# Reordering the routing, linear-attention and activation steps inside the visits of a macaron MoE block

### What does this kernel compute?

```python
x = x + 0.5 * ffn(layernorm(x))      # x: 2 x 2048 x 128, float32
x = x + attn(layernorm(x))
x = x + 0.5 * ffn(layernorm(x))

def attn(x):                          # P = 32 features
    q = x @ Wq.T; k = x @ Wk.T; v = x @ Wv.T
    q1 = elu(q @ proj) + 1            # max(q, 0) + exp(min(q, 0))
    k1 = elu(k @ proj) + 1
    kv = einsum('blp,bld->bpd', k1, v)
    return (q1 @ kv) / (sum(q1) + 1e-8)

def ffn(x):                           # 4 experts, 128 -> 512 -> 128, top 1
    e = argmax(x @ Wg + bg)           # per row
    return gelu(x @ W1[e] + b1[e]) @ W2[e] + b2[e]
```

### Which lines change?

It moves steps within and between visits and leaves the computation alone. On ScalarE the exponentials of three groups go from visit 18 to visit 17, the fourth group from visit 1 to the start of visit 2 of the next phase, and the Gelus at the seam of two phases are no longer held back by one visit. On VectorE features go from visit 0 to visit 18 for two groups, `la_z` from visit 1 to 0, and `route_hots` and `route_src` from the head of a visit to its end. On TensorE the row sum is split over visits 0, 1 and 2, `la_fold` goes ahead of `la_q`, and the second half of `inverse` goes behind the first layer. On GpSimd one power operation goes ahead of a gather.

```diff
--- before.py
+++ after.py
@@ -493,7 +493,7 @@
                 attention_pow(0, v)
             for v in range(V):
                 s = V + v
-                if v not in (FIRST1, V - 1):
+                if v < V - 1:
                     attention_pow(1, v)
                 begun(s)
                 if v + NEXT0 < T:
@@ -502,7 +502,7 @@
                     place_tiles(2)
                 if v >= FIRST1:
                     gather_first(1, 0, s, v - FIRST1)
-                if v in (FIRST1, V - 1):
+                if v == V - 1:
                     attention_pow(1, v)
             for v in range(V):
                 s = 2 * V + v
@@ -845,12 +845,6 @@
                         la_gt(o)
                     if 4 <= v < 4 + NG:
                         lb_x2(o, v - 4)
-                r = (0, 1) if ph == 0 else (1, ph - 1)
-                hot_at = HOT0 if ph == 0 else HOT1
-                if ph < B + 1 and v == hot_at + 2:
-                    route_hots(ph + 1)
-                if ph < B and v == hot_at + 4:
-                    route_src(*r)
                 if ph == 0 and v == 0:
                     norm(0, 5)
                 for ahead in norms_of(ph, v):
@@ -871,19 +865,23 @@
                             la_scaled(b, g)
                 if f == 0 and v == 18:
                     la_variance(b, NG - 1)
+                    la_features(b, 0, 2)
                 if ph in (1, 2):
                     if v == 0:
-                        la_features(o, 0, NG - 1)
-                    if v == 1:
+                        la_features(o, 2, 3)
                         la_z(o, 0, NG - 1)
                     if v == 3:
                         la_kv(o)
                 if ph < B + 1:
+                    r = (0, 1) if ph == 0 else (1, ph - 1)
+                    hot_at = HOT0 if ph == 0 else HOT1
                     if v == hot_at:
                         route_hot(*r)
                     if v == hot_at + 1:
                         route_slots(*r)
-                    if ph == 2 and v == hot_at + 3:
+                    if v == hot_at + 2:
+                        route_hots(ph + 1)
+                    if v == hot_at + (3 if ph == 2 else 4):
                         route_src(*r)
                     if v == hot_at + 5:
                         route_visits(*r)
@@ -1080,14 +1078,12 @@
                     if v == 1:
                         side_kq(o, NG - 1)
                     if v == 3:
+                        la_fold(o)
                         la_q(o)
-                        la_fold(o)
                     if 4 <= v < 4 + NG:
                         lb_num(o, v - 4)
                 if ph < B + 1 and v == hot_at + 2:
                     counts(ph + 1)
-                if ph < B and v == hot_at + 4:
-                    inverse(ph + 1, 2, 4)
                 if s + UP_LEAD < 2 * B * V:
                     up(s + UP_LEAD)
                 if (ahead := chunk_ahead(s, UP_LEAD + 1)):
@@ -1097,14 +1093,19 @@
                 if ph < B and v - 1 in TURNS:
                     side_kq(ph, TURNS.index(v - 1))
                 if ph in (1, 2):
+                    if v == 0:
+                        la_sum(o, 0, 2)
                     if v == 1:
-                        la_sum(o, 0, 2)
+                        la_sum(o, 2, 3)
                     if v == 2:
-                        la_sum(o, 2, 4)
+                        la_sum(o, 3, 4)
                     if v == 3:
                         la_kv(o)
-                if ph < B + 1 and v == hot_at + 3:
-                    inverse(ph + 1, 0, 4 if ph == 2 else 2)
+                if ph < B + 1:
+                    if v == hot_at + 3:
+                        inverse(ph + 1, 0, 4 if ph == 2 else 2)
+                    if v == hot_at + 4 and ph < 2:
+                        inverse(ph + 1, 2, 4)
 
 
         @block.scalar
@@ -1193,13 +1194,10 @@
             gelu(2)
             for s in range(2 * B * V):
                 ph, v = divmod(s, V)
+                if ph in (1, 2) and v == 2:
+                    la_exp(ph - 1, 3, 4)
                 for ahead in groups_of(ph, v):
                     copy_in(*ahead)
-                late = ph in (1, 2) and v in (0, 1, 2)
-                if late and v == 1:
-                    la_exp(ph - 1, 3, 4)
-                if late and v > 0:
-                    gelu(s + UP_LEAD - 1)
                 if ph in (1, 2):
                     o = ph - 1
                     if v == 0:
@@ -1208,16 +1206,18 @@
                         la_part(o)
                     if v == 3:
                         la_q(o)
-                if s + UP_LEAD < 2 * B * V and not (late and v < 2):
+                if s + UP_LEAD < 2 * B * V:
                     gelu(s + UP_LEAD)
                 if ph < B and v in TURNS:
                     side_copy(ph * NG + TURNS.index(v))
                 hot_at = HOT0 if ph == 0 else HOT1
                 if ph < B + 1 and v == hot_at + 2:
                     place_lanes(ph + 1)
-                    for g in range(hots_of(ph + 1), NG):
+                    for g in range(hots_of(ph + 1), NG - 1):
                         hots(ph + 1, g)
-                if ph < B and v == 18:
+                if ph < B + 1 and v == hot_at + (2 if hots_of(ph + 1) == NG - 1 else 3):
+                    hots(ph + 1, NG - 1)
+                if ph < B and v == 17:
                     la_exp(ph, 0, 3)
```

### What did one profiled run look like?

How to read it: one execution, slowest core, us unless ns; L and a number is a source line. 1 busy time by engine, 2 the same in 40 slices (tenths; PEclk the granted TensorE clock), 3 DMA queues, 4 the chain that set the end, 5 groups by cost and what they waited for, 6 DMA issues and landing times. The chain is left out here.

```text
span 248.0 us, 6224 instructions
## 1 busy us (share of the span) xinstructions
PE 209.3 (84%) x1696; PEld 194.3 (78%) x1696; DVE 158.6 (64%) x639; ACT 131.0 (53%) x416; POOL 162.9 (66%) x219
## 2 busy tenths in 40 slices
PE   3869794996999989999889997999698288777992
PEld 3859684995999978889788886889597278667992
DVE  2856971489688987798878578797954133433432
ACT  1305263469565579347866639446732264545660
POOL 7311889756658784243257888488888867786674
PEclk9996899799899999999999999999979689999999
DMA  4996469783435444056206743147417645444311
GB/s 112 357 314 167 140 217 321 278 215 120 138 131 188 173 164 146 1 214 259 107 13 247 252 142 124 48 176 295 171 48 249 199 137 172 158 162 169 112 45 42
DMA packets 28454, 41.69 MB, mean 168 GB/s; under 512 B 7795, under 2 KB 14851, under 8 KB 28422
## 3 DMA queue, kind: packets, MB, share of 16 engines
q1 hardware_dynamic: 24448, 34.24, 39.6%
q0 software_dynamic: 3072, 6.82, 10.3%
q10 hardware_dynamic: 902, 0.23, 0.4%
HBM read 9.41 MB, written 6.82 MB: 65 GB/s over the span
## 5 line engine op out<-in xcount | busy, mean ns | idle before, releaser
L1136 ACT ACTIVATE hT<-U,slab 128x128 f32<-128x128 f32 x304 | 86.8, 371 | 66.4 <-PE U L964 49.5
L964 PE MATMUL U<-hT_in,slab 128*128 (+1 forms) x608 | 86.3, 287 | 1.2 <-issue 1.1
L975 PE MATMUL DN<-W,hT 128*128 (+1 forms) x608 | 84.5, 284 | 0.0
L964 PEld LDWEIGHTS U<-hT_in,slab 128*128 128x128 f32 x608 | 77.1, 199 | 3.3 <-issue 2.4
L975 PEld LDWEIGHTS DN<-W,hT 128*128 128x128 f32 x608 | 76.8, 198 | 1.0 <-issue 0.8
L428 POOL DMA_INDIRECT G<-rows,src x64 | 62.8, 982 | 17.9 <-issue 11.1
L732 DVE SCALAR_TENSOR_TENSOR G<-DN,mask,G 128x128 f32 (+1 forms) x76 | 26.5, 348 | 46.2 <-PE DN L975 22.6
L414 POOL MEMSET rest<- 128x512 f32 x72 | 37.8, 524 | 15.3 <-DVE G L732 9.3
L440 POOL DMA_INDIRECT out_dram<-G x32 | 31.7, 991 | 8.1 <-issue 6.7
L955 PE MATMUL TR<-ident,xn 128*128 128x128 f32 x64 | 15.7, 297 | 18.4 <-DVE xn L708 10.4
L708 DVE TENSOR_SCALAR xn<-G 128x128 f32<-128x128 f32 x64 | 26.7, 427 | 6.3 <-DMA G<-rows,src 6.1
(11 more groups left out here) (159 smaller groups left out, 220.2 us busy)
## 6 DMA issues: line engine op xcount, KB each, us to landing
slab<-W SPq DMA_DIRECT2D x76, 322.0 KB
rows<-G SPq DMA_DIRECT2D x8, 288.0 KB, 2.2
rows<-X SPq DMA_DIRECT2D x4, 512.0 KB, 7.5
X<-in_L_attn_x_dram SPq DMA_DIRECT2D x4, 256.0 KB, 6.3
W<-in_L_ffn_W_dram SPq DMA_DIRECT2D x1, 1024.0 KB, 9.5
X<-in_L_attn_x_dram SPq DMA_DIRECT2D x2, 512.0 KB, 8.1
W<-in_L_ffn_W_dram SPq DMA_DIRECT2D x4, 256.0 KB, 5.0
G<-rows,src POOLq DMA_INDIRECT x64, 3.0
```

Source lines behind the costliest of these rows:

```text
L964: i = eng.matmul(U[s % 3][:, c * P:(c + 1) * P], slab[s % NSLAB][:, c * P:(c + 1) * P], hT_in[ph % 2][:, bass.ds(v * P - expert_at[s], P)] ...
L975: i = eng.matmul(DN[s % 2][:, 0:D], hT[s % NHT][:, c * P:(c + 1) * P], W2[:, bass.ds(expert_at[s] + c * NE * D, D)], start=(c == 0 and not ...
L1136: i = eng.activation(hT[s % NHT][:, c * P:(c + 1) * P], U[s % 3][:, c * P:(c + 1) * P], ACT.Gelu, bias=slab[s % NSLAB][:, F + c:F + c + 1])
```

### What were the times without the change?

| what | value |
|---|---|
| three runs | 250.03, 247.73, 248.47 us; median 248.47 |
| the profiled execution, its time and its span | 250.03 us, span 248.0 us |
| TensorE matmul busy | 209.3 us, 84% of the span |
| GpSimd busy | 162.9 us, 66% |
| VectorE busy | 158.6 us, 64% |
| ScalarE busy | 131.0 us, 53% |

### Faster or slower?

Change in run time: +0.67%.

| | kernel before | kernel after |
|---|---|---|
| median (runs) | 247.66 us (20) | 248.52 us (20) |
| lowest and highest | 245.28 to 251.56 us | 246.95 to 250.58 us |
| ratio, 95% interval | | 1.0067 (1.0040 to 1.0094) |
| the profiled execution, its time and its span | 250.03 us, 248.0 us | 249.78 us, 247.7 us |

By its ratio the change made the kernel 0.7% slower, about 1.7 us; the ratio leaves out slow executions, those over 1.5% above the fastest of their kernel (four of the 20 of before, none of after), and the medians over all 20 differ by 0.86 us. The profiled execution of before was 2.4 us over the median of the 20 and lost about 3 us to late gathers at 38 to 44 us, ahead of anything that the change moves.

A forecast was written before the change was run, and what follows sets the result against it. The prediction took TensorE to set the pace where the change acts. Its terms, 0.5 + 2.0 - 0.5 - 0.8 = 1.2 us less, gave 247.3 us, with a range of 244.0 to 249.6.

The forecast's parts named there:

- ScalarE changes its table twice more at each seam: At both seams: ScalarE has work for only 10 to 11 of 14 to 16 us, so nothing was charged.
- Holding back the Gelus cost TensorE little: At the first two seams: TensorE idles at most 0.8 and 2.3 us; ending the hold gains 0.5 us for both together.
- Moving the first layer ahead of the last product of the inversion: In the routing: TensorE's waits of 1.00 and 1.27 us for ScalarE's slots nearly vanish, 2.0 us less.
- VectorE's slots come later, behind a normalisation and a residual: In the third phase: slots come about 0.7 us later, ending some 0.3 us behind GpSimd's operand; 0.5 us lost.
- The row list comes later and delays the gathers: Row list found at the visit's end delays the following phase's gathers; GpSimd already waited 2.02 us; 0.8 us charged.
- the strongest case: In all three routings: late row list, gathers 1 to 2 us late each time; about 251 us; slower by over 1%: 0.16.

### Why was the prediction wrong?

The change made the kernel 0.67% slower (interval 0.40 to 0.94%), and I had forecast 247.3 us against 248.47, about 0.5% faster. The measured 248.52 us lies in my range of 244.0 to 249.6 us, and the outcome "within 1%" was the likeliest one named. That speaks for the width of the range and not for the mechanism: the direction was wrong.

The main cause is that the Gelus at the two seams (the passage from one phase to the next) are no longer held back. That puts Gelus between the third and the fourth exponential, and ScalarE loads its function table eight times of 1.28 us at the seams instead of four. Ending the hold alone, on the kernel before, made it 0.84% slower (0.52 to 1.17%). With Abs in place of Exp, so that no load is left, the whole change ran at 0.9894 (0.9843 to 0.9945) of the kernel before, where with Exp it ran at 1.0067. The kernel before with Abs ran at 0.9970, so without loads the rest of the change wins.

The second cause is that VectorE makes its one-hot slots at the end of a visit and not at its head. With this step alone put back the change ran at 1.0001 (0.9969 to 1.0034), all eight loads still there. Late slots alone cost nothing measurable, so their price, 0.66%, falls due only together with the rest of the change.

The table has all kernels. The seam half is the move of exponentials, Gelus, features and row sum without the routing, the routing half the rest. The inversion column is TensorE's wait ahead of the product of slots and tile numbers that inverts the permutation; the columns in us are from one execution each.

| kernel | loads at the seams | both seams, us | inversion, us | ratio to before |
|---|---|---|---|---|
| before | 4 | 35.10 | 5.9 | 1 |
| whole change | 8 | 35.96 | 6.8 | 1.0067 |
| seam half | 8 | 35.51 | 7.0 | 1.0045 |
| Gelus not held back, alone | 8 | 35.30 | 6.5 | 1.0084 |
| whole change, slots at the head | 8 | 35.97 | 3.9 | 1.0001 |
| routing half | 4 | 34.90 | 6.3 | 1.0039 |
| late slots alone | 4 | 34.94 | 6.4 | 0.9975 |
| before, Abs | 0 | 34.01 | 5.8 | 0.9970 |
| seam half, Abs | 0 | 34.32 | 6.4 | 0.9912 |
| whole change, Abs | 0 | 34.33 | 5.9 | 0.9894 |

The steps, one by one:

- ScalarE changes its table twice more at each seam, and since it has work for only 10 to 11 of these 14 to 16 us, I charged nothing. This is the step that failed. The count was right and the price wrong. At the first seam a load with the exponentials behind it holds back the copy that TensorE's next transposition needs (1.03 us, 0.60 before), and the load ahead of the fourth exponential holds back the features of the row sum (1.19 us). An engine that is half idle can still be late at the moment when it is asked. The first seam grew from 16.22 to 17.54 us while TensorE's work in it stayed at 15.4 us, and with Abs it took 15.47 us. At the second seam no price shows: it took 18.88 us before, 18.42 after, and 18.86 after with Abs. The Trainium skill, in "ScalarE: Activation LUTs", section "What ACT_TABLE_LOAD costs", gives 1283 ns for a load, and the traces agree (1283 ns). The Trainium skill adds in the same section a drain of about 1380 ns, 2.66 us in all for a switch. Here an exponential starts 1.29 us after the start of its load (88.81 behind 87.52), the load starts 0.02 us behind the Gelu ahead of it, and so a switch took 1.3 us; the measurement decides. The Trainium skill says in the same page's section "Rules for kernel authors" to group functions by table set and do all of one set before switching. In this kernel the held back Gelus did that.
- Holding back the Gelus cost TensorE little, and I took 0.5 us for ending it at both seams. Taking the hold away gave nothing: alone it cost 0.84%. What the new order of features and sums is worth shows without the loads, 0.58% (0.9912 against 0.9970).
- Moving the first layer ahead of the last product of the inversion was to save 2.0 us of waiting for ScalarE's slots. The direction was right and the size was not. With VectorE's slots back at the head of the visit the two waits fell from 1.00 and 1.27 us to 0.78 and 0.74 us, 0.75 us in sum, because the same change has ScalarE make these slots a visit later, behind a Gelu. The inversion column falls by 2.0 us in that kernel, from 5.9 to 3.9, but by luck: the other 1.2 us are missing because TensorE ran at a mean granted clock of 0.57 ahead of the first routing in that one execution and came late by itself, at 57.08 us, when VectorE's slots had been ready since 57.00 us.
- VectorE's slots come later, behind a normalisation and a residual. I had charged that only in the third phase, with 0.5 us. In the change as it stands the waits ahead of the first products grew by 0.6, 1.1 and 0.5 us in the three routings: the third as charged, the other two for nothing in my sum. The waits for these slots went from 1.6 to 5.9 us in all, some of them in place of a wait for GpSimd's operand (2.04 us before).
- The row list comes later and delays the gathers: 0.8 us, and in the strongest case much more. The delay came and its price did not show. Counted from the result of visit 10 of the second phase, the row list was written 7.4 us behind it (5.5 before), and the first gather for the third phase started 8.9 us behind it (5.9 before), the power operation standing ahead of it as well. VectorE's waits for gathered rows from there to the end of the seam rose from 1.6 to 2.9 us, but the stretch from visit 10 of the second phase to visit 4 of the third took 36.6 us, 36.8 before.

What stays open: how the 1.7 us split. In one trace of each, the seams account for 0.86 us and the inversion for 0.9 us. But repeated executions differ by about 1 us from one to the next, and the ten traces differ most ahead of visit 13 of the first phase (by 3.8 us) and in the last 65 us (by 3.5 us); ratios here are known to some 0.35%. So the two halves (1.0045 and 1.0039) cannot be told apart. The kernels with Abs also compute other features, and so route other rows in the second half; their first seam is not touched by that, the second seam and the phases behind it may be. The step that only frees the Gelus costs 2 us in time and shows 0.2 us at its seams, and no run here was made to find the rest.

### What carries over to other kernels?

Before you split a batch of one transcendental function by letting another run between, count the table loads and look for what each holds back, not at the busy share of ScalarE. When an order looks odd, as Gelus held back by a visit do, find out what it keeps together. When a move takes a wait away, look whether another move of the same change makes the next operand of the same instruction late: a wait goes only when its last operand comes earlier. And when a wait has gone from a trace, look at the granted clock ahead of it before you credit the move: a slow engine waits less.

### What did the runs show of the hardware that I had not expected?

Each return from Gelu to Exp and back cost two loads of 1.28 us, and Abs none (no load at the seams of the three kernels with it). The Trainium skill says in "ScalarE: Activation LUTs", section "Table sets: the hidden batching unit", that cheap functions such as abs and copy are in every set; the traces agree.

TensorE's granted clock can fall to 1.2 GHz (half of 2.4 GHz) after waits, and need not. In the third phase of the kernel after TensorE waited for slots for 2.12, 0.26 and 0.34 us, and then the first layer took 1.91 us and the second 1.67 us, against 1.06 us for the next first layer. The mean granted clock from 178 to 182 us was 0.59:

```profile
175.78 0.25 PE L936 MATMUL S<-AV,SL 128*128 128x32 bf16 x4 [2.12 <-DVE SL L663]
...
176.29 0.27 PE L936 MATMUL S<-AV,SL 128*128 128x32 bf16 x4 [0.26 <-DVE SL L663]
...
176.89 0.36 PE L936 MATMUL S<-AV,SL 128*128 128x32 bf16 x8 [0.34 <-DVE SL L663]
...
178.31 1.91 PE L962 MATMUL U<-hT_in,slab 128*128 x8
...
180.02 1.67 PE L973 MATMUL DN<-W,hT 128*128 x8
...
181.52 1.06 PE L962 MATMUL U<-hT_in,slab 128*128 x8
...
178.00:182.00 4.00, 4.00 (x24) 4.00 (x24) 1.19 (x5) 1.14 (x4) 3.34 (x4) 0.59 0.12 37
```

With the slots back at the head of the visit TensorE waited 2.04 and 0.17 us in the same place, and the clock stayed at 1.00 from there to 182 us. The mean clock of the 20 runs of after lies between 0.941 and 0.972, and over these runs the time falls as the clock rises (correlation -0.60).

In the last 60 us, where GpSimd issues its indirect transfers in pairs, TensorE's results were taken up late. In the kernel before, the second layer of visit 16 ends by its row at 189.52 us, and VectorE, idle for 6.79 us, takes it up at 195.60:

```profile
188.46 1.06 PE L975 MATMUL DN<-W,hT 128*128 x8
...
195.60 0.35 DVE L732 SCALAR_TENSOR_TENSOR G<-DN,mask,G 128x128 f32 x1 [6.79 <-remote]
```

ScalarE waited 5.20 us in the same place, and the kernel after shows it too (5.86 us on VectorE). In the second phase, where its transfers do not come in pairs, a Gelu starts 0.04 us after the end of its first layer. The ends of matmuls are modelled in these rows. The Trainium skill says in "Perfetto Trace Analysis", section "Summary: the profiler window per engine type", that the end reported for TensorE is an estimate. So the trace cannot tell whether the work or its signal was late, and no run here was made for it. It lies in both kernels and does not explain their difference.
